# LoRA tiles padded to 128 rows, and a new order of the first FFN, in a macaron layer on eight cores

## The diff under test

The LoRA factors' tile gets 128 partitions instead of 32; the lower 96 are set to zero by VectorE and GpSimd, and TensorE waits for that. TensorE transposes x between the second and the third LoRA matmul, runs both sums of squares ahead of the fourth part of the own rows' FFN, and transposes the own rows for attention ahead of the matmul that keeps x; four filler matmuls around there are left out. VectorE makes all of effT and adds the squares before it takes up the past rows, and ScalarE does its part for the past rows after the squares.

```diff
-        lora_sb = sb("lora_sb", [R, 2, HID])
+        lora_sb = sb("lora_sb", [P, 2, HID])
 ...
             pe.wait_ge(lora_in, 16)
+            pe.wait_ge(lora_padded, 2)
             for k in range(KT):
+                if k == KT // 2:
+                    pe.wait_ge(ident_in, 16)
+                    turn_norm(0, OWN)
                 pe.matmul(lora_bank[k][:, :], lora_sb[:, 0, k * P:(k + 1) * P], lora_sb[:, 1, :], start=True, stop=True)\
                   .then_inc(lora_made, 1)
-            pe.wait_ge(ident_in, 16)
-            turn_norm(0, OWN)
             ffn(0, OWN, (0, 1, 2))
             sum_squares(0)
+            sum_squares(1)
             ffn(0, OWN, (3,))
-            sum_squares(1)
             turn_norm(0, PAST)
             ffn(0, PAST)
 
+            turn_norm(1, OWN)
             pe.wait_ge(ffn_added, 1)
             pe.matmul(out_bank[:, :], ident, x[:, OWN, :], start=True, stop=False, skip_group_check=True)\
               .then_inc(x_kept, 1)
-            keep_warm(1, lin_bank)
-            turn_norm(1, OWN)
-            keep_warm(3, lin_bank)
 ...
-            act.dma_start(lora_sb[:, :, :], lora).then_inc(lora_in, 16)
+            act.dma_start(lora_sb[0:R, :, :], lora).then_inc(lora_in, 16)
 ...
             find_rstd(0, OWN)
-            find_rstd(0, PAST)
             copy_norm(0, OWN)
             for k in range(KT):
                 act.wait_ge(eff_made, k + 1)
                 act.activation(effsq[k], effT[:, k, :], ACT.Square).then_inc(squared, 1)
+            find_rstd(0, PAST)
 ...
+            dve.memset(lora_sb[R:2 * R, :, :], 0.0).then_inc(lora_padded, 1)
             statistics(0, OWN)
             normalise(0, OWN)
-            statistics(0, PAST)
             for k in range(KT):
-                if k == KT // 2:
-                    normalise(0, PAST)
                 make_eff(k)
             add_squares(0)
             add_squares(1)
+            statistics(0, PAST)
+            normalise(0, PAST)
             add_ffn_own()
 ...
             pool.memset(eps[:, :], EPS).then_inc(eps_set, 1)
+            pool.wait_ge(eps_set, 1)
+            pool.memset(lora_sb[2 * R:P, :, :], 0.0).then_inc(lora_padded, 1)
+            pool.wait_ge(lora_padded, 2)
             pool.wait_ge(mag_in, 16)
```

More of the change, by code:

```diff
@@ L164, in layer_program @@
             sem("ident_in"), sem("tables_in"), sem("lora_in"), sem("mag_in"), sems("fw_in", KT))
-        squares_added, eps_set, mag_halved, x_kept, eff_scaled, out_copied = (
-            sem(s) for s in ("squares_added", "eps_set", "mag_halved", "x_kept", "eff_scaled", "out_copied"))
+        lora_padded, squares_added, eps_set, mag_halved, x_kept, eff_scaled, out_copied = (
+            sem(s) for s in ("lora_padded", "squares_added", "eps_set", "mag_halved", "x_kept", "eff_scaled", "out_copied"))
         eff_summed, col_summed, eff_centred = sem("eff_summed"), sem("col_summed"), sem("eff_centred")
```

## The program it belongs to

```python
def _L0_ffn_ref(x, W, lora_A, lora_B, magnitude):      # W 512x512, lora_A 32x512, lora_B 512x32
    base = einsum('bsi,oi->bso', x, W)
    lora = einsum('bsr,or->bso', einsum('bsi,ri->bsr', x, lora_A), lora_B)
    eff_W = W + lora_B @ lora_A
    column_norm = sqrt(sum(eff_W * eff_W, axis=1))
    return (base + lora) / column_norm * magnitude

x = hidden_states                                       # 4 x 256 x 512, float32
x = x + 0.5 * _L0_ffn_ref(_layernorm(x), ...)
x = x + _L0_attn_ref(_layernorm(x), ...)                # 32 heads, 8 kv heads
x = x + 0.5 * _L0_ffn_ref(_layernorm(x), ...)
```

## Where the time went without the edit

| | before |
|---|---|
| time, median of 3 runs | 164.72 us (164.56 to 164.73) |
| the profiled execution's own time | 164.67 us |
| its span, slowest core (core 2) | 162.5 us |
| spans of the eight cores | 160.3 to 162.5 us; cores 0 and 4: 160.3, 160.6 |
| mean granted clock of TensorE, core 0, core 2 | 0.989, 0.979 of full speed |
| TensorE busy | 152.5 us, 94% of the span |
| VectorE, ScalarE, GpSimd busy | 60%, 61%, 49% |
| TensorE in the chain that ended last | 87% |
| start of the past rows' FFN, core 0, core 2 | 20.00, 21.97 us |

### One profiled run, no edit

The page is one execution under the profiler, slowest core; times in us unless marked ns, Lnnn a source line. Parts: engine busy times, 40 slices in busy tenths (PEclk is TensorE's granted clock), DMA queues, the critical chain, the costliest instruction groups (busy, mean ns, idle before and its releaser), DMA issues.

```text
span 162.5 us, 2594 instructions; the slowest of 8 cores (160.3 to 162.5 us)
## 1 busy us (share of the span) xinstructions
PE 152.5 (94%) x726; PEld 111.3 (69%) x726; DVE 97.8 (60%) x320; ACT 98.7 (61%) x344; POOL 79.4 (49%) x81
## 2 busy tenths in 40 slices
PE   7989969985999999999999999999999999999992
PEld 7734435563956875785687688688768967687781
DVE  0366156245299369739927863993697598356551
ACT  3125042127876977877797686769668876973130
POOL 1012030035433984695396469439745953986100
PEclk9975899999999999999999999999999999999999
DMA  5999990009975294657719365662800330000001
GB/s 151 199 304 334 332 333 10 4 5 255 260 258 177 81 271 144 234 143 244 226 48 301 114 222 145 242 183 81 262 0 0 113 149 0 0 0 2 4 0 65
DMA packets 5102, 23.96 MB, mean 147 GB/s; under 512 B 576, under 2 KB 960, under 8 KB 3040
## 3 DMA queue, kind: packets, MB, share of 16 engines
q1 hardware_dynamic: 4752, 23.33, 46.2%
q10 hardware_dynamic: 336, 0.46, 1.1%
HBM read 23.53 MB, written 0.26 MB: 146 GB/s over the span
## 4 chain that ended last, share of the span: by engine, by line
PE 87%; ACT 6%; DVE 2%; issue 2%; POOL 1%; DVEq 0%; ACTq 0%; POOLq 0%
PE bank L309 16%; PE bank L324 16%; PE bank L259 6%; PE bank L420 5%; PE bank L273 5%; PE bank L390 4%; PE bank L345 4%; PE bank L453 4%; PE bank L449 4%; PE bank L347 4%; PE bank L280 2%; PE bank L372 2%; PE bank L475 2%; PE bank L397 2%; PE bank L250 1%
## 5 line engine op out<-in xcount | busy, mean ns | idle before, releaser
L940 POOL TENSOR_TENSOR wo_lo<-wo_raw,wo_hi 128x512 fp32r<-128x512 f32 x32 | 43.2, 1362 | 3.8 <-ACT wo_hi L498 3.6
L324 PE MATMUL bank<-wkv_raw,xT 128*128 128x256 f32 x128 | 30.2, 380 | 1.4 <-DVE rs_k L775 1.4
L309 PE MATMUL bank<-wq_raw,xT 128*128 128x512 f32 x64 | 30.2, 594 | 0.0
L324 PEld LDWEIGHTS bank<-wkv_raw,xT 128*128 128x128 f32 x128 | 23.7, 190 | 4.9 <-DVE rs_k L775 1.6
L918 POOL TENSOR_TENSOR rc_q<-rc_q,rs_q 128x512 f32<-128x512 f32 x8 | 10.2, 1271 | 30.2 <-DVE rs_q L757 30.2
L836 DVE CUSTOM_DVE_ANT_0 sc<-bank,cst 128x128 f32<-128x128 f32 x32 | 7.5, 288 | 21.3 <-PE bank L390 21.2
L498 ACT ACTIVATE wo_hi<-wo_raw 128x512 fp32r<-128x512 f32 x32 | 19.8, 625 | 0.0
L633 ACT ACTIVATE sc<-sc,scmin 128x128 f32<-128x128 f32 x32 | 12.4, 390 | 7.0 <-DVE scmin L836 7.0
L309 PEld LDWEIGHTS bank<-wq_raw,xT 128*128 128x128 f32 x64 | 10.9, 190 | 7.9 <-issue 7.6
L345 PE MATMUL bank<-wo_hi,o_r 128*128 128x512 f32 x32 | 15.5, 485 | 0.0
L546 ACT ACTIVATE es_q<-bank,nmax_q 128x128 f32<-128x128 f32 x32 | 11.3, 367 | 4.5 <-DVE rs_q L757 4.5
(11 more groups left out here) (119 smaller groups left out, 310.4 us busy)
## 6 DMA issues: line engine op xcount, KB each, us to landing
wq_raw<-wq_dram SPq DMA_DIRECT2D x8, 1024.0 KB, 5.9
wo_raw<-wo_dram SPq DMA_DIRECT2D x8, 1024.0 KB, 5.9
wkv_raw<-wkv_dram SPq DMA_DIRECT2D x8, 512.0 KB, 6.3
effT<-fwT_dram SPq DMA_DIRECT2D x4, 256.0 KB, 7.3
cst<-consts_dram SPq DMA_DIRECT2D x1, 512.0 KB, 13.3
x<-xs_dram SPq DMA_DIRECT2D x1, 256.0 KB, 3.4
x<-xs_dram ACTq DMA_DIRECT2D x1, 256.0 KB, 8.0
mT<-mag_dram SPq DMA_DIRECT2D x1, 256.0 KB, 8.4
```

The lines of the kernel that those rows point to most:

```text
L309: mm = pe.matmul(q_bank[:, :], xT[:, k, OWN, :], wq_raw[u % QBUF][:, k, :], start=first, stop=last)
L324: mm = pe.matmul(kv_made_in[:, t, :, :], xT[:, k, t, :], wkv_raw[u % 2][:, k, :], start=k == 0, stop=k == KT - 1)
L940: pool.tensor_tensor(wo_lo[g % OBUF][:, h, :], wo_raw[g % 2][:, h, :], wo_hi[g % OBUF][:, h, :].bitcast(F32), ALU.subtract).then_inc(wo_lo ...
```

## Expected

TensorE's order was taken to set the time where the change acts. Core 2's new order saves 5.3 us, giving 159.4, plus 0.2 for late effT slices: likeliest 159.6 us, range 158.6 to 161.9.

## On the chip

The edit saved 3.0% of the run time.

| | before | after |
|---|---|---|
| time, median | 164.64 us (164.48 to 164.73, 4 runs) | 159.76 us (159.17 to 160.05, 4 runs) |
| ratio, 95% interval | | 0.9697 (0.9662 to 0.9733) |
| the profiled execution's own time | 164.67 us | 159.17 us |
| its span, slowest core | 162.5 us (core 2) | 157.4 us (core 6) |
| spans of the eight cores | 160.3 to 162.5 us | 156.1 to 157.4 us |

Executions in which one half of the cores ran over 1% longer than the other at a lower clock are left out of all times and ratios in this document.

The account below looks back on a forecast made before the run.

Parts of the forecast that it names:

- zero rows keep the clock up like full tiles: Own rows' FFN after LoRA: zero rows keep TensorE's clock up as full tiles would, which the 5.3 us saving needs.
- The sum of 5.3 us: Core 2 from LoRA to q: past FFN at 17.3 instead of 21.97, first q projection 22.1 instead of 27.88; saves 5.3 us.
- the wait for the past rows' normalisation: At the q projection: this normalisation, still 3.4 us behind the past FFN, holds the second half of q by 0.5 us.
- The 0.2 us put on for late tiles of the FFN weight: Allowance added to the 159.4 us sum in case effT slices come late: 0.2 us.
- the earlier past FFN of core 0: Core 0 starts the past FFN 2.0 us before core 2, span 2.2 us shorter, so a gain here reaches the end.
- with a low clock the new order would still save 3.2 us (161.5): If the low stretch stays, the own FFN ends near 18.5 and the order saves 3.2 us, about 161.5; one chance in four.
- the low clock may move to later work: Low stretch moves onto past FFN, q and kv, their 10 us growing by over 5.3, about 166; slower overall 0.04.

## Review

### Why the forecast of 159.6 us held, and which of its steps did not

The main cause: in the first FFN TensorE no longer runs at the lower clock level, and the slowest of the eight cores is the time. In the profile of the kernel before, all eight cores had one low stretch around the own rows' FFN and no other (mean granted clock from 12.4 to 17.4 us 0.53 on core 2, 0.76 on core 0); in the profile of the kernel after, all eight have 1.00 there. What such stretches cost can be seen without any edit, in eleven more runs of the kernel before: of their 88 cores (eight in each run), the nine whose mean clock over the whole run was 1.00 ended at 158.4 to 158.8 us, the 51 at 0.979 at 161.7 to 162.6. The new order adds 1.9 us of its own up to the start of the past rows' FFN.

Two parts of the change act on the clock. With the padding alone no core of three runs had a mean clock of 0.979 or less (60 of 88 before), but in one of the runs a core still fell in the first FFN and ended 2.1 us behind the next; the ratio was 0.983. With the order alone two to four cores in every run ended at 161.8 to 162.3 us, about 4 us behind the rest (ratio 0.995); in the profile these are the two cores that fell in the first FFN. With both, no core of four runs was below 0.989 (ratio 0.970). The gains of the parts, 1.7% and 0.5%, add up to less than the 3.0% of both; as the first rests on three runs that differ by 2 us, the size of that difference is not well known.

- **That zero rows keep the clock up like full tiles: right, on seven of eight cores.** With only the padding added, a core that starts LoRA at 6.70 us and waits the same 0.69 us as before ran at 1.00 from 12.4 to 17.4 us, where a core of the kernel before that starts at 6.71 had 0.56. It reached the past rows' FFN 12.2 us after LoRA instead of 15.1. The eighth core, with a wait of 1.90 us, had 0.66. The Trainium skill ("TensorE: Matmul & The Clock Gate", Part 1, on the HAM clock gate) says that the clock is throttled by default and that activity of the array releases it. The trace agrees in so far as both levels occur, 0.50 and 1.00. It also shows a core, in the kernel with the order alone, whose TensorE was busy for 3.50 of 3.50 us with 32-row matmuls among its work, and whose clock then fell to 0.50.
- **The sum of 5.3 us: right in its terms, where the cores can be compared.** Core 1 starts LoRA at 6.7 us in both kernels. Its past rows' FFN starts 10.3 us after LoRA (10.5 forecast, 15.1 before), of which the padding alone gives 2.9 and the order 1.9; the first q projection comes another 1.07 us closer, without fillers and with the own rows' transposes ahead of the x matmul; the wait for the past rows' normalisation takes 0.7 back (0.5 forecast). The span of that core fell by 5.1 us. The 0.2 us put on for late tiles of the FFN weight do not show on core 1; on core 5, where TensorE waited ahead of both sums of squares, the past rows' FFN starts 10.7 us after LoRA.
- **That the earlier past FFN of core 0, which had the better clock, shows what a gain there is worth: half wrong.** The forecast took the 2.0 us that core 0 is ahead of core 2 together with its clock. But core 0 also began LoRA at 5.78 us and core 2 at 6.83, so 1.05 of the 1.97 us was the start, and only the rest is left for the clock. LoRA begins right behind the first thirteen fillers, and these take unequal times (in the kernel after 4.60 us on core 5, 5.90 on core 1). What the lead was used for, that time gained there reaches the end, stands: 2.2 us of span, and 5.1 on core 1.
- **That with a low clock the new order would still save 3.2 us (161.5): wrong in size.** With the order alone the kernel took 164.27 to 164.43 us, 0.5% less than before. The forecast had the LoRA matmuls end near 10.9 us and the own FFN near 18.5. On the slowest core the fall came during the second half of the LoRA matmuls, which took 2.79 us instead of 1.98; the own FFN began at 12.13, and its fourth part at 19.07. The past rows' FFN started 0.76 us earlier than before and the first unit's transposes of k 1.12 earlier; a second low stretch in that unit then took 0.93 back.
- **That the low clock may move to later work: it did, in part.** The forecast had this only as the way to slower, on the past FFN, q and kv. TensorE's wait for the first unit's k and v (0.69 and 1.37 us idle around the transposes of k) is as long as before, but now the clock fell behind it on four of eight cores, at a cost of 0.94 us each. Nine fillers in that wait kept it at 1.00 on all eight, so filling the wait is enough to keep the clock; why the same wait did no harm before is not known. The Trainium skill (the same page, "A second HAM failure mode") tells of a kernel whose frequent short idle spells between groups of matmuls make the clock swing between its levels. The trace agrees in part: here two spells, 0.69 and 1.37 us, were followed by one fall, and on four cores by none.
- **Why the total fits all the same: partly luck.** In the profiled run these four cores had started LoRA at 5.5 to 6.0 us, about 1 us before cores 1 and 3 (6.7), which had no second low stretch: 156.8 to 157.4 us for the ones, 157.1 for the others. An unforeseen loss met an earlier start that was not in the sum either, and the core that set the time, core 6, is one of the four. What decides the second fall from run to run and core to core was not tried.

### What to carry to other kernels

Look at the granted clock by stretch and by core ahead of any busy time. A busy stretch at half clock costs about half its length: on core 2 of the kernel before the clock was low from about 10.3 to 17.1 us, and where the padding alone kept it up the same work took 2.9 us less. The time is that of the one core which still has such a stretch, so that two remedies which each help most cores may show little alone and more together. Here a matmul of 32 contraction rows could be padded to 128 with zeros at no cost in matmul time (0.86 us either way). When a stretch is shortened, read the granted clock behind the next waits too, for a wait that was harmless before may now be followed by a fall.

### What the runs showed of the hardware that was not expected

- On core 1, TensorE was busy for 3.80 of 3.80 us from 6.7 to 10.5 us and for 6.21 of 6.90 us from 10.5 to 17.4 us in the kernel before and in the one after alike; the granted clock of the second stretch was 0.55 and 1.00. The busy share alone does not tell the clock. From the window tables, before and then after:

```profile
6.70:10.50 3.80, 3.80 (x9) 1.40 (x8) 1.68 (x5) 0.49 (x2) 0.00 (x0) 0.93 1.00 236
10.50:17.40 6.90, 6.21 (x12) 2.88 (x12) 4.08 (x7) 2.68 (x6) 1.49 (x1) 0.55 0.90 237
```

```profile
6.70:10.50 3.80, 3.80 (x13) 1.93 (x13) 2.07 (x4) 1.43 (x3) 0.00 (x0) 1.00 0.82 230
10.50:17.40 6.90, 6.21 (x18) 2.89 (x17) 5.00 (x9) 3.79 (x8) 2.40 (x2) 1.00 0.92 251
```

- An idle spell of 1.90 us was followed by a low clock although all matmuls ahead of it had 128 rows (the padding alone, core 4: 0.66 from 12.4 to 17.4 us); one of 0.69 us at the same place on core 2 was not, and neither was one of 1.40 us on core 0.
- With one program the cores of a chip differ in this: in one run two of eight fell with the order alone, four of eight in the first attention unit of the changed kernel.
- In the profile of the kernel before, the later a core began LoRA, the lower its clock from 12.4 to 17.4 us: 0.76 at 5.78 us, 0.64 at 6.36, 0.59 at 6.60, 0.53 at 6.83. Why the start matters was not tried.
